# Linear attention for pairs of batches in plain fp32 on halves of the array

### What is the reference?

```python
def _L0_xattn_ref(q, k, v, Wq, Wk, Wv, Wo, bo, g):   # q, k, v: [batch, 64, 512], HEADS = DIM_HEAD = 8, 64
    qh = jnp.einsum('bcn,oc->bon', q, Wq).reshape(b, HEADS, DIM_HEAD, -1)
    kh = jnp.einsum('bcn,oc->bon', k, Wk).reshape(b, HEADS, DIM_HEAD, -1)
    vh = jnp.einsum('bcn,oc->bon', v, Wv).reshape(b, HEADS, DIM_HEAD, -1)
    qh = jax.nn.softmax(qh, axis=-2) * SCALE
    kh = jax.nn.softmax(kh, axis=-1)
    context = jnp.einsum('bhdn,bhen->bhde', kh, vh)
    out = jnp.einsum('bhde,bhdn->bhen', context, qh).reshape(b, HIDDEN, -1)
    out = jnp.einsum('bcn,oc->bon', out, Wo) + bo[None, :, None]
    norm = jnp.maximum(jnp.sqrt(jnp.sum(out * out, axis=1, keepdims=True)), 1e-12)
    return out / norm * g * np.sqrt(DIM)

x = x + _L0_xattn_ref(_layernorm(x), ctx, ctx, ...)
x = x + _L0_ffn_ref(_layernorm(x), ...)
x = x + _L1_xattn_ref(_layernorm(x), ctx, ...)
x = x + _L1_ffn_ref(_layernorm(x), ...)
```

### What does the change do?

The linear attention works on a pair of batches at a time. The operands of projections and context products are no longer split in two parts: each product is one plain fp32 product, with a batch of 64 rows on one half of the array and the other batch of the pair on the other half (halves of the rows in projections and mix, halves of the columns in context and output). The splitting steps of the weights, of the inputs and of the transposed keys are gone, and the context parts that the second attention needs are written where they are used, with no transfer in between. The loads of the second attention's first weights wait for the projections alone. Buffers are laid out anew, and every engine's list of steps is another. Core of the diff:

```diff
...
+    project_k:0.0 project_k:0.1 project_q:0.0 value_output project_k:0.2 project_k:0.3 project_q:0.1
+    transpose_k:0.0.0 project_k:1.0 transpose_k:0.0.1 project_q:0.2 transpose_k:0.1.0 transpose_k:0.1.1 context:0.0
+    transpose_k:0.2.0 context:0.1 project_q:0.3 transpose_k:0.2.1 transpose_k:0.3.0 transpose_k:0.3.1 context:0.2
...
+    layer_rstd:0 layer_rstd:1 context_low:0 context_low:1 normalise_q:0.0.0 normalise_q:0.0.1 normalise_q:0.1.0
+    normalise_q:0.1.1 normalise_q:0.2.0 normalise_q:0.2.1 normalise_q:0.3.0 normalise_q:0.3.1 normalise_q:1.0.0
...
-            sp.wait_ge(S["o_stored"], HB)
-            for s in range(2):
-                sp.wait_ge(S[f"ct_stored{s}"], 16 * HP)
+
+            sp.wait_ge(S["q_proj"], 2 * HC * HP)
+            sp.wait_ge(S["k_proj"], 2 * HC * HP)
...
-            def project(n, j):
-
-
-                s, cols = n % 2, slice(j * P, (j + 1) * P)
-                if n == 0 and j == 0:
-                    pe.wait_ge(S["w_ready"], 1)
+            def project_q(p, j):
+
+                if p == 0 and j == 0:
+                    pe.wait_ge(S["wq_in"], 16)
                 if j == 0:
-                    pe.wait_ge(S["x_stacked"] if n else S["first_x_stacked"], max(n, 1))
-                at_least(pe, S["q_sub"], HC * n + j - 1)
-                nc.tensor.matmul(query_banks[j % 2][:], x_st[s][:, cols], wq_h[:], start=True, stop=False)
-                nc.tensor.matmul(query_banks[j % 2][:], x_st[s][:, cols], wq_l[:], start=False,
-                                 stop=True).then_inc(S["q_proj"], 1)
-                if n == 0 and j == 0:
-                    pe.wait_ge(S["w_ready"], 2)
+                    pe.wait_ge(S["xn_ready"], p + 1)
+                for b in range(2):
+                    at_least(pe, S["q_sub"], at_pair(p, j, b) - 1)
+                    nc.tensor.matmul(query_banks[b][:], xn[p][rows(b), j * P:(j + 1) * P], wq_raw[rows(b), :],
+                                     start=True, stop=True).then_inc(S["q_proj"], 1)
+
+            def project_k(p, j):
+
+                if p == 0 and j == 0:
+                    pe.wait_ge(S["wk_in"], 16)
                 if j == 0:
-                    pe.wait_ge(S["c_stacked"], n + 1)
-                at_least(pe, S["k_exp"], HC * n + j - 1)
-                nc.tensor.matmul(kp[j % 2][:], wk_h[:, cols], c_st[s][:], start=True, stop=False)
-                nc.tensor.matmul(kp[j % 2][:], wk_l[:, cols], c_st[s][:], start=False,
-                                 stop=True).then_inc(S["k_proj"], 1)
-
-            def transpose_q(n, j):
+                    pe.wait_ge(S[f"c_in{p}"], 16)
+                for b in range(2):
+                    at_least(pe, S["k_exp"], at_pair(p, j, b) - 1)
+                    nc.tensor.matmul(kp[b][:], wk_raw[rows(b), j * P:(j + 1) * P], cn[p][rows(b), :], start=True,
+                                     stop=True).then_inc(S["k_proj"], 1)
...
-            def context(n, j):
+            def context(p, j):
 
                 if j == 0:
-                    pe.wait_ge(S["ct_split"], n + 1)
-                    if n == 0:
+                    pe.wait_ge(S[f"ct_in{p}"], 16)
+                    if p == 0:
                         pe.wait_ge(S["wvo_ready"], 1)
-                    at_least(pe, S["g_copied"], n)
-                pe.wait_ge(S["kt_low"], HC * n + j + 1)
-                both = c_parts[n % 2][:, j, :, :].rearrange("p r t -> p (r t)")
-                nc.tensor.matmul(gmp[:], both, kT_h[j % 2][:], start=(j == 0), stop=False)
-                nc.tensor.matmul(gmp[:], both, kT_l[j % 2][:], start=False,
-                                 stop=(j == HC - 1)).then_inc(S["g_step"], 1)
+                    at_least(pe, S["m_scaled"], p)
+                pe.wait_ge(S["kt_copied"], at_pair(p, j, 1) + 1)
+                for b in range(2):
+                    mm = nc.tensor.matmul(gmp[rows(b), :], cT[p][:, j, (1 - b) * SEQ:(2 - b) * SEQ], kT[j % 2][b][:],
+                                          start=(j == 0), stop=(j == HC - 1))
+                mm.then_inc(S["g_step"], 1)
...
-            def mix(n):
-
-                pe.wait_ge(S["g_copied"], n + 1)
-                at_least(pe, S["o_stored"], n)
+            def mix(p):
+
+                pe.wait_ge(S["g_copied"], p + 1)
+                at_least(pe, S["o_stored"], p)
                 for c in range(HC):
-                    mm = nc.tensor.matmul(op0[:, c * P:(c + 1) * P], gsb[:, c * P:(c + 1) * P],
-                                          wvo[:, c * P:(c + 1) * P], start=True, stop=True)
+                    for b in range(2):
+                        mm = nc.tensor.matmul(mix_banks[b][:, c * P:(c + 1) * P], gsb[rows(b), c * P:(c + 1) * P],
+                                              wvo[rows(b), c * P:(c + 1) * P], start=True, stop=True)
                 mm.then_inc(S["m_done"], 1)
 
-            def output(n):
-
-                pe.wait_ge(S["m_scaled"], n + 1)
-                pe.wait_ge(S["qt_copied"], HC * (n + 1))
+            def output(p):
+
+                pe.wait_ge(S["m_scaled"], p + 1)
+                pe.wait_ge(S["qt_copied"], 2 * HC * (p + 1))
                 for c in range(HC):
-                    mm = nc.tensor.matmul(op0[rows(n % 2), :], mT[n % 2][:, c, :], qxT[n % 2][:, c, :], start=(c == 0),
-                                          stop=(c == HC - 1))
+                    for b in range(2):
+                        mm = nc.tensor.matmul(op0[rows(b), :], mT[b][:, c, :], qxT[b][:, c, :], start=(c == 0),
+                                              stop=(c == HC - 1))
...
-                if j % 2 == 1:
-                    at_least(act, S["g_step"], HC * n + j - 1)
-                    nc.scalar.activation(kT_h[1][:], tkp[:], ACT.Copy).then_inc(S["kt_high1"], 1)
...
-            def context_high(n):
-
-                act.wait_ge((S["ct_in0"], S["ct_in1"])[n % 2], 16 * (n // 2 + 1))
-                at_least(act, S["g_step"], HC * (n - 1))
-                at_least(act, S[f"ct_stored{n % 2}"], n // 2 * 16)
-                nc.scalar.activation(c_parts[n % 2][:, :, 0, :], cT[n % 2][:], ACT.Copy).then_inc(S["ct_high"], 1)
-
-            def store_context(n):
-
-                act.wait_ge(S["ct_split"], n + 1)
-                columns = context_columns(context_t, (n // 2, n % 2)).rearrange("p c r t -> p (c r) t")
-                act.dma_start(plain(columns), plain(c_parts[n % 2][:].rearrange("p c r t -> p (c r) t"))).then_inc(
-                    S[f"ct_stored{n % 2}"], 16)
-
...
+            def context_high(p):
+
+                act.wait_ge(S[f"ct_in{p}"], 16)
+                nc.scalar.activation(context_pair(context_t, p, 0), cT[p][:], ACT.Copy).then_inc(S["ct_high"], 1)
...
-            def stack_x_low(n):
-
-                s, r, other = n % 2, rows(n % 2), rows(1 - n % 2)
-                pool.wait_ge(S["x_high"], n + 1)
-
-                chain.link(nc.gpsimd.memset(pool_spare[:], 0.0))
-                nc.gpsimd.tensor_tensor(x_st[s][other, :], xn[r, :], plain(x_st[s][r, :]),
-                                        ALU.subtract).then_inc(S["x_stacked"], 1)
-                pool.wait_ge(S["x_stacked"], n)
-
...
-            def low_k(n, j):
-
-                pool.wait_ge((S["kt_high0"], S["kt_high1"])[j % 2], HC // 2 * n + j // 2 + 1)
-                at_least(pool, S["g_step"], HC * n + j - 1)
-                nc.gpsimd.tensor_tensor(kT_l[j % 2][:], kT[j % 2][:], plain(kT_h[j % 2][:]),
-                                        ALU.subtract).then_inc(S["kt_low"], 1)
-
-            def context_low(n):
-
-                pool.wait_ge(S["ct_high"], n + 1)
-                nc.gpsimd.tensor_tensor(c_parts[n % 2][:, :, 1, :], cT[n % 2][:], plain(c_parts[n % 2][:, :, 0, :]),
...
+            def context_low(p):
+
+                pool.wait_ge(S["ct_high"], p + 1)
+                nc.gpsimd.tensor_tensor(context_pair(context_t, p, 1), cT[p][:], plain(context_pair(context_t, p, 0)),
                                         ALU.subtract).then_inc(S["ct_split"], 1)
...
-            def first_stack_low():
-
-
-                dve.wait_ge(S["x_high"], 1)
...
-            def weights_high():
-
-                dve.wait_ge(S["w_in"], 32)
-                nc.vector.tensor_copy(wq_h[:], wq_raw)
-                link(nc.vector.tensor_copy(wk_h[:], wk_raw))
-
-            def weights_low(which):
-
-                low, unsplit, high = ((wq_l, wq_raw, wq_h), (wk_l, wk_raw, wk_h))[which]
-                nc.vector.tensor_tensor(low[:], unsplit, plain(high[:]), ALU.subtract).then_inc(S["w_ready"], 1)
...
-            def high_k(n, j):
-
-                dve.wait_ge(S["kt_copied"], HC * n + j + 1)
-                at_least(dve, S["g_step"], HC * n + j - 1)
...
```

More of the change, by code:

```diff
@@ L56 @@
 PE_ORDER = """
[L57 to L71, removed]
@@ new lines @@
+    context:0.3 project_k:1.1 transpose_q:0.0.0 mix:0 transpose_q:0.0.1 transpose_q:0.1.0 project_q:1.0
```

(165 more changed lines are left out.)

321 lines of the change are left out of this document (147 added, 174 removed).

### What did one profiled run look like?

How to read it: one execution, slowest core, us unless ns; L and a number is a source line. 1 busy time by engine, 2 the same in 40 slices (tenths; PEclk the granted TensorE clock), 3 DMA queues, 4 the chain that set the end, 5 groups by cost and what they waited for, 6 DMA issues and landing times.

```text
span 289.9 us, 4964 instructions; the slowest of 8 cores (287.1 to 289.9 us)
## 1 busy us (share of the span) xinstructions
PE 261.6 (90%) x1558; PEld 217.9 (75%) x1558; DVE 204.9 (71%) x414; ACT 206.0 (71%) x536; POOL 196.8 (68%) x222
## 2 busy tenths in 40 slices
PE   0558899997999759999899999999999999999895
PEld 0436676777577746989788898889888989988684
DVE  1897999999632865768776668665766576778863
ACT  2387898985765756999868787778778877577520
POOL 2548889978802895998968778877887788322460
PEclk9995999999999997999999999999999999999999
DMA  5485001220005983134550552355326520941001
GB/s 131 141 266 171 5 19 36 74 61 12 2 0 159 260 268 114 18 124 149 182 181 5 181 170 73 127 177 175 119 69 182 183 71 5 221 155 61 0 2 72
DMA packets 14009, 32.06 MB, mean 111 GB/s; under 512 B 5792, under 2 KB 6560, under 8 KB 13984
## 3 DMA queue, kind: packets, MB, share of 16 engines
q1 hardware_dynamic: 9536, 30.17, 34.4%
q10 hardware_dynamic: 4448, 1.57, 2.1%
HBM read 30.17 MB, written 0.52 MB: 106 GB/s over the span
## 4 chain that ended last, share of the span: by engine, by line
PE 76%; POOL 7%; DVE 7%; ACT 4%; issue 2%; DMA 2%; SPq 1%; ACTq 0%; POOLq 0%; DVEq 0%
PE tqp L1464 6%; PE tqp L1466 5%; PE tqp L1465 5%; PE op L1464 5%; PE op L446 5%; PE op L1466 5%; PE op L1465 5%; PE kp L590 4%; PE tkp L407 3%; PE kp L574 2%; PE gmp L1466 2%; PE gmp L1465 2%; PE gmp L1464 2%; PE qp L602 2%; PE qp L1464 2%
## 5 line engine op out<-in xcount | busy, mean ns | idle before, releaser
L1051 POOL TENSOR_TENSOR l_wkq<-raw_kq,l_wkq 128x768 fp32r<-128x768 f32 x32 | 60.4, 1891 | 8.4 <-ACT l_wkq L857 8.4
L911 ACT ACTIVATE p_exp<-kp,bias 128x128 f32<-128x128 f32 x64 | 22.7, 366 | 10.5 <-DVE bias L1346 10.5
L1464 PE MATMUL op<-l_wkq,latent_t 128*128 128x512 f32 x64 | 27.5, 430 | 0.7 <-DVE qs L1336 0.7
L1464 PE MATMUL tqp<-l_wo,oT 128*128 128x512 f32 x64 | 26.5, 414 | 0.9 <-issue 0.9
L857 ACT ACTIVATE l_wkq<-raw_kq 128x768 fp32r<-128x768 f32 x32 | 26.8, 843 | 0.3
L1076 POOL TENSOR_TENSOR p_norm<-p_exp,prec 128x512 f32<-128x512 f32 x16 | 21.8, 1365 | 7.5 <-DVE prec L1352 7.4
L1329 DVE TENSOR_REDUCE q_ss<-q_sq 128x4 f32<-128x512 f32 x16 | 11.0, 685 | 21.8 <-ACT q_sq L887 21.8
L1465 PE MATMUL op<-l_wkq,latent_t 128*128 128x512 f32 x64 | 25.5, 398 | 0.0
L1466 PE MATMUL op<-l_wkq,latent_t 128*128 128x512 f32 x64 | 25.5, 398 | 0.0
L1466 PE MATMUL tqp<-l_wo,oT 128*128 128x512 f32 x64 | 25.3, 395 | 0.0
L1465 PE MATMUL tqp<-l_wo,oT 128*128 128x512 f32 x64 | 25.2, 394 | 0.0
(11 more groups left out here) (241 smaller groups left out, 893.5 us busy)
## 6 DMA issues: line engine op xcount, KB each, us to landing
raw_kq<-in_l_w SPq DMA_DIRECT2D x16, 768.0 KB, 5.0
raw_kv<-in_l_w SPq DMA_DIRECT2D x8, 512.0 KB, 8.0
obuf<-in_l_w SPq DMA_DIRECT2D x8, 512.0 KB, 5.6
raw_wo<-in_l_w SPq DMA_DIRECT2D x8, 512.0 KB, 4.0
context_t<-c_parts ACTq DMA_DIRECT2D x4, 256.0 KB, 3.1
raw_kq<-in_f_wq SPq DMA_DIRECT2D x3, 256.0 KB, 6.0
raw_kq<-in_f_sc SPq DMA_DIRECT2D x3, 256.0 KB, 8.3
xres<-in_x SPq DMA_DIRECT2D x2, 256.0 KB, 4.5
```

The lines of the kernel that those rows point to most:

```text
L911: last = nc.scalar.activation(pe_[:, a, :], sp_[:, a * P:(a + 1) * P], ACT.Exp, bias=bias[:, a:a + 1], scale=L1_SCALE, accum_out=psum_[:, ...
L1051: nc.gpsimd.tensor_tensor(kq(group, 1, q * KQ_PIECE, KQ_PIECE), raw_piece(raw_kq, q, KQ_PIECE), plain(kq(group, 0, q * KQ_PIECE, KQ_PIECE) ...
L1464: nc.tensor.matmul(out, stationary[0], moving[0], start=first, stop=False)
```

### How long did it take before?

| what | before |
|---|---|
| time, median of 3 runs | 292.35 us (292.24 to 292.94) |
| profiled execution, span of its slowest core | 289.9 us |
| spans of the 8 cores | 287.1 to 289.9 us |
| TensorE busy | 261.6 us, 90% of the span |
| VectorE, ScalarE, GpSimd busy | 204.9, 206.0, 196.8 us |
| mean granted TensorE clock, cores | 0.982 to 0.994 |

### What was expected?

The prediction took VectorE to set the pace once TensorE saved about 8 us. It summed 4 us from the earlier start, 5 us from lost casts and about 2 us at the end: 11 us, 281 us, range 274 to 291 us.

### Did it help?

The edit saved 1.5% of the run time.

The changed kernel takes 288.18 us (median of 4 runs, 287.49 to 289.14) against 292.38 us: 4.2 us less, a ratio of 0.985 with a 95% interval of 0.982 to 0.988. 281 us was forecast.

A forecast was written before the change was run, and what follows sets the result against it.

The forecast's parts named there:

- TensorE starts 4 us earlier: At the kernel's start: nothing has to be split before the first projection, so it begins 4 us earlier than 11.92 us.
- saves 8 us of work in the first stage: TensorE up to the last output product: with overlapping partners, 48 products cost 21.5 us and output 7.2 us, saving about 8 us.
- VectorE then sets the pace: Stage up to the last output product: VectorE becomes the limit, keeping four operations of about 0.68 us per tile, 43.5 us.
- everything behind the last output product stays as it is: Behind the last output product: the 23.7 us chain to the attention and the 178 us after it keep their length.
- VectorE's lost casts: VectorE in the stage up to the last output product: eight casts of 0.64 us disappear, 5.1 us, counted as 5 us gained.
- the last output: End of the stage: the last pair's output is one product of two halves instead of two in a row, about 2 us.
- Partners on two halves overlap: TensorE's plain products: each works on half the array beside its partner, so 48 cost 21.5 us instead of 43 us.
- The forecast's way to a slower kernel, no overlap: TensorE's half products: without overlap, 21 us more work, about 13 absorbed, time 300 us; slower in all had chance 0.13.

### Why the forecast of 281 us was wrong

The forecast was 11 us faster: TensorE starts 4 us earlier, saves 8 us of work in the first stage, VectorE then sets the pace, and everything behind the last output product stays as it is. The kernel became 4.2 us faster, 288.2 us: inside the range of 274 to 291 us and in the direction that was forecast, but with less than half of the forecast gain. That it lies in the range is luck: on the slowest core the start and the stage together became 1.0 us longer, and a gain that was not forecast came from behind them.

The main cause of the shortfall is that the rewritten stage gave none of the 7 us forecast for it (5 from VectorE's lost casts and 2 from the last output). On the quickest core of either kernel, from TensorE's first product to the end of the last output product, TensorE works 67.4 us where it worked 68.8 us, 1.4 us less and not 8, and waits 10.2 us where it waited 7.3 us. Of the saving that is missing, 3.7 us are the 23 more changes between whole array and halves, at 0.16 us each. On the slowest cores half clock takes about 4 us more.

What gain there is lies behind that stage. From the last output product's end to the end of the span the slowest core went from 201.6 to 197.2 us, 4.4 us less, all of it before the second pair is transposed for the attention (25.1 us behind the last output product instead of 29.9 us); from there on both kernels take the same 172 us. In that stretch the kernel before split the second attention's first weights on GpSimd and ScalarE (1.8 and 0.8 us of its chain) and had 3.4 us at half clock. The weights now come while the linear attention still runs, and most of their splitting is done before the second pair's norm. With these weights loaded late again, and split where that was done before, the kernel took 297.2 us, 9 us more, in the same stretch. That shows that the new orders need the early weights; that the early weights brought the 4.4 us is likely but not shown. The step of the forecast that the chain behind the stage stays as it is was wrong, in favour of the change.

Point by point:

- Start 4 us earlier: right for the first projection, which starts at 7.5 us instead of 11.9 us, when its weights land, since nothing is split first. About 1.5 us of that is order alone: the products of the value and output weights, which stood ahead of it at 10.3 us, now stand behind it.
- Partners on two halves overlap: right. Four output products took 3.58 us one after another before, and eight take 3.58 us now. The forecast's way to a slower kernel, no overlap, did not come.
- TensorE saves 8 us, the term that failed. It was worked out from columns alone. The output did give 7.2 us, but each change between the whole array and halves costs TensorE about 0.16 us: a pair of half projections takes 1.06 us, not 0.9, and a group of four transposes 0.60 us, not 0.44, when half products stand next to it. A product on half of the array set into each group of transposes cost 0.34 us more than one on the whole array of the same length, for its two changes, and with no more waits, so it is the change that costs and not a wait. The Trainium skill's page "TensorEngine Tiling (Array Packing)", section "Tiling Modes", says that changing the tiling mode drains TensorE; the 0.17 us per change here agree. Between the first projection and the last output product the trace has 32 such changes where there were 9 before: 23 x 0.16 = 3.7 us, about half of the forecast saving. There are also six changes between two kinds of halves, whose price was not measured. What else kept the work from shrinking is open.
- VectorE sets the pace: wrong. The chain of waits has no step of VectorE between 20.2 and 87.8 us, and TensorE waits for it only once in the stage, 0.3 us. It was busy for 3.4 to 4.9 us of each 5 us in the middle of the stage, where it had been busy for 4.3 to 5.0 us. TensorE, in its fixed order, was the limit together with ScalarE: 6.5 us of waits for copies of transposes, which follow each other through one bank, where there had been 1.3 us. That these longer waits come from the order of the steps was not tried.
- The clock was left out. In the changed kernel TensorE starts on 2.13 us pairs at half clock and waits for exponentials between them, and the clock stays low until 13 us on one core and 27 us on the slowest. With TensorE's early waits filled by transposes that nobody reads, no core fell to half clock in the stage, all cores ended at 280.1 to 281.7 us, and the time was 283.8 us: about 4 us of the shortfall. Transposes ahead of the first projection alone did not help (288.7 us), as the clock fell again in the waits; in that execution a core with 17.0 us of half clock ended at 288.0 us and one with none at 279.3 us. The Trainium skill's page "TensorE: Matmul & The Clock Gate", section "HAM oscillation — how this bites in real kernels", tells of a kernel whose waits for transfers between its groups of products bring the clock down again; here waits for exponentials did, to 0.66 of the clock from 10 to 15 us on the slower of these two cores.

Together, on the slowest core: 4.4 us earlier, 5.4 us longer in the stage, 4.4 us shorter behind it. Even with the clock up the stage is hardly shorter than before: 75.6 us (7.3 to 82.9) from the first projection on, against 76.4 us on the slowest and 74.6 us on the quickest core of the kernel before. So the forecast's own mechanism, less work in the stage, gave next to nothing. The sum closes: of the 11 us, 7 us in the stage did not come, about 4.4 us came from behind it, and the clock took about 4.4 us, which leaves 4 us; 4.2 us were measured.

What stays open: how the 4.4 us behind the stage divide between the early weights, the new order of TensorE's steps there, and the stretch of 3.4 us at half clock near 110 us that each core of the kernel before had and only one of the eight has now. A later load was tried only with the new orders around it. Nor was filling the early waits tried in the kernel before, whose slowest core was at half clock for 6.8 us between 21 and 28 us: it might gain there too, so the 4 us are what the clock cost the changed kernel, and not a difference between the two kernels.

### What carries over to other kernels?

Count the changes between array modes beside the columns: halves that alternate with whole-array transposes lose at each change some of what overlap gives. Putting steps of one mode together should save changes; it was not tried here. Look at each core's clock and at the durations of like products, not at the busy share alone: a start with waits between products can stay at half clock for different times on different cores, and the slowest core is the metric. When a rewritten stage frees memory early, see what load that lets start and what then moves in the chain behind, for the gain may be there.

### What was not expected of the hardware?

A change between a whole-array product and one on half of it costs 0.16 to 0.17 us. Filling TensorE's early waits with products that nobody reads made the kernel about 4 us faster (283.8 against 288.2 us), though it adds work. The mean granted clock of a core misleads for the start: the slowest core's is 1.000, while its products took twice as long until its records begin at 27.0 us.
